# Joined waits ahead of the decay and step-size products, and 62 of each 64 columns in the long products

**Profile.** The page is one execution under the profiler, slowest core; times in us unless marked ns, Lnnn a source line. Parts: engine busy times, 40 slices in busy tenths (PEclk is TensorE's granted clock), DMA queues, the critical chain, the costliest instruction groups (busy, mean ns, idle before and its releaser), DMA issues.

```text
span 1066.1 us, 36058 instructions
## 1 busy us (share of the span) xinstructions
PE 936.5 (88%) x15878; PEld 545.9 (51%) x15878; DVE 781.5 (73%) x1672; ACT 594.9 (56%) x1038; POOL 141.6 (13%) x90
## 2 busy tenths in 40 slices
PE   3677799999999999999999999999999999998754
PEld 2354655646464554646464554646465564645211
DVE  1527679696878869596877969697877969696633
ACT  1225357484756657484756747475756748474422
POOL 1102111111112111111111101111211111110000
PEclk9569899999999999999999999999999999999968
DMA  3000032331514133241514133241513233150533
GB/s 128 1 22 2 22 97 66 103 89 36 156 32 137 46 95 78 65 127 33 160 29 123 48 107 81 60 132 33 160 28 114 53 108 85 27 146 19 153 89 89
DMA packets 68700, 84.78 MB, mean 80 GB/s; under 512 B 18624, under 2 KB 35008, under 8 KB 68544
## 3 DMA queue, kind: packets, MB, share of 16 engines
q1 hardware_dynamic: 68544, 82.47, 27.8%
HBM read 77.87 MB, written 4.59 MB: 77 GB/s over the span
## 4 chain that ended last, share of the span: by engine, by line
PE 46%; DVE 26%; issue 11%; ACT 10%; POOL 4%; DMA 2%; DVEq 0%; POOLq 0%; SPq 0%; ACTq 0%
PE psum L422 9%; DVE hid L1435 7%; PE psum L772 6%; PE psum L386 5%; PE psum L779 3%; POOL st L363 3%; ACT hid L1061 3%; DVE Y L1317 3%; PE psum L661 2%; DVE NA L1303 2%; PE psum L700 2%; PE psum L616 2%; PE psum L690 2%; PE psum L595 1%; PE psum L610 1%
## 5 line engine op out<-in xcount | busy, mean ns | idle before, releaser
L1061 ACT ACTIVATE hid<-psum,rest 128x512 f32<-128x512 f32 x256 | 165.8, 687 | 97.0 <-PE psum L772 69.0
L1435 DVE TENSOR_TENSOR hid<-hid,gate_in 128x512 f32<-128x512 f32 x256 | 166.6, 684 | 20.9 <-DMA gate_in<-gate_rows 12.2
L772 PE MATMUL psum<-xnT,w_up 64*128 64x512 f32 x512 | 145.4, 645 | 13.3 <-ACT hid L1061 13.3
L779 PE MATMUL psum<-hid,rest 128*64 128x512 f32 x512 | 137.6, 615 | 13.3 <-DVE hid L1435 11.7
L363 POOL TENSOR_TENSOR st<-st,first 128x8 f32<-128x8 f32 x32 | 58.1, 1816 | 493.7 <-DVE st L1174 493.7
L1317 DVE TENSOR_TENSOR Y<-psum,rest 128x512 f32<-128x512 f32 x80 | 54.9, 687 | 32.8 <-PE psum L595 32.8
L1012 ACT COPY X<-psum 128x512 f32<-128x512 f32 x64 | 37.5, 586 | 67.5 <-PE psum L610 67.5
L595 PEld LDWEIGHTS psum<-X,NA 64*64 64x64 f32 x2560 | 46.1, 138 | 47.8 <-ACT X L1012 26.2
L772 PEld LDWEIGHTS psum<-xnT,w_up 64*128 64x128 f32 x512 | 39.1, 187 | 53.9 <-ACT hid L1061 47.2
L1208 DVE SCALAR_TENSOR_TENSOR xm<-delta,first,x1T 128x512 f32<-128x512 f32 x96 | 66.1, 745 | 0.0
L1327 DVE COPY sa<-psum 128x128 f32<-128x128 f32 x64 | 18.7, 292 | 61.8 <-PE psum L661 61.8
(11 more groups left out here) (200 smaller groups left out, 2041.4 us busy)
## 6 DMA issues: line engine op xcount, KB each, us to landing
gate_in<-gate_rows SPq DMA_DIRECT2D x128, 512.0 KB, 5.1
xin<-in_x SPq DMA_DIRECT2D x16, 512.0 KB, 4.2
out<-y SPq DMA_DIRECT2D x64, 62.0 KB
front<-in_front SPq DMA_DIRECT2D x1, 865.0 KB, 5.9
rest<-in_rest SPq DMA_DIRECT2D x1, 601.0 KB, 6.9
w_up<-in_up SPq DMA_DIRECT2D x1, 512.0 KB, 7.7
gate_rows<-gateT SPq DMA_DIRECT2D x32, 16.0 KB
first<-in_first SPq DMA_DIRECT2D x1, 336.0 KB, 4.4
```

Of the source, the lines that this page charges most:

```text
L772: mm(bank[4 + a][:], w_up[dup[a], e, :], xnT[dup[a], :], start=True, stop=True).then_inc(S["up_done"], 1)
L779: last = mm(bank[7][dup[a], :], w_down[:, e, :], hid[:, e % 2, a, :], start=False, stop=(e == EXPERTS - 1), skip_group_check=True)
L1061: activation(hid[:, e % 2, a, :], bank[4 + a][:], ACT.Gelu, bias=b_up[:, e:e + 1]).then_inc(S["act_done"], 1)
L1435: tt(hid[:, e % 2, a, :], hid[:, e % 2, a, :], gate_in[:, e % GATE_SLOTS, a, :], ALU.mult).then_inc(S["weighted"], 1)
```

**Old kernel.**

| | before |
|---|---|
| median of three runs | 1063.82 us |
| profiled execution: time, span | 1067.89 us, 1066.1 us |
| TensorE busy (products) | 936.5 us, 88% |
| VectorE busy | 781.5 us, 73% |
| ScalarE busy | 594.9 us, 56% |
| GpSimd busy | 141.6 us, 13% |
| mean granted TensorE clock | 0.964 |
| chain of waits | TensorE 46%, VectorE 26%, issue 11%, ScalarE 10%, GpSimd 4%, DMA 2% |

**Reference program.**

```python
xr, xw, xk, xv, xa, xg = [x + delta * x_mix[i] for i in range(6)]
r = xr @ W_r
w = DECAY_SCALE * jax.nn.sigmoid(jnp.tanh(xw @ A_w) @ B_w + b_w)   # decay
k = xk @ W_k
a = jax.nn.sigmoid(xa @ A_a @ B_a + b_a)                           # step size
g = jax.nn.sigmoid(xg @ A_g) @ B_g
...
for e in range(E):                                                  # E = 8
    h = jax.nn.gelu(jnp.einsum('bsd,dh->bsh', xn, W1[e]) + b1[e], approximate=False)
    y_e = jnp.einsum('bsh,hd->bsd', h, W2[e]) + b2[e]
    y = y + y_e * w_full[..., e, None]
```

**Change tried.** The waits for the mix for a and the mix for k are moved ahead of the decay product before them. A view `filled` takes the first 62 of each 64 columns, and the long products, their evictions, the weighting by gates and the scaling ahead of the scan go through it. Tiles whose unused columns are read later are cleared once at the start: three more on GpSimd, four on VectorE. The order of the products and of the groups stays.

```diff
+        def filled(t):
+
+            return t.rearrange("p (g t) -> p g t", t=HALF)[:, :, 0:CHUNK]
...
-            for tile in (delta[:], hT[:], NA[:], gate[:], table_seat[:]):
+            for tile in (delta[:], hT[:], table_seat[:], sig_w[:], kk2[:], NA[:], gate[:], ffnT[:]):
...
                 pe.wait_ge(S["mix_w"], nth(q, "mix_w"))
-                for r in range(2):
-                    last = mm(bank[2][dup[1 - r], :], block(W_W1, r), xm[dup[r], M_W, :], start=True, stop=True)
-                last.then_inc(S["w1_proj"], 1)
                 pe.wait_ge(S["mix_a"], nth(q, "mix_a"))
                 for r in range(2):
-                    last = mm(bank[3][dup[r], :], w_a[dup[r], dup[r]], xm[dup[r], M_A, :], start=True, stop=True)
+                    last = mm(filled(bank[2][dup[1 - r], :]), block(W_W1, r), filled(xm[dup[r], M_W, :]), start=True, stop=True)
+                last.then_inc(S["w1_proj"], 1)
+                for r in range(2):
+                    last = mm(filled(bank[3][dup[r], :]), w_a[dup[r], dup[r]], filled(xm[dup[r], M_A, :]), start=True, stop=True)
                 last.then_inc(S["a_proj"], 1)
...
                 pe.wait_ge(S["w1_act"], nth(q, "w1_act"))
-                for r in range(2):
-                    last = mm(bank[2][dup[1 - r], :], block(W_W2, r), low_w[dup[r], :], start=True, stop=True)
-                last.then_inc(S["w2_proj"], 1)
                 pe.wait_ge(S["mix_k"], nth(q, "mix_k"))
                 for r in range(2):
-                    last = mm(bank[0][dup[r], :], block(W_K, r), xm[dup[r], M_K, :], start=True, stop=True)
+                    last = mm(filled(bank[2][dup[1 - r], :]), block(W_W2, r), filled(low_w[dup[r], :]), start=True, stop=True)
+                last.then_inc(S["w2_proj"], 1)
+                for r in range(2):
+                    last = mm(filled(bank[0][dup[r], :]), block(W_K, r), filled(xm[dup[r], M_K, :]), start=True, stop=True)
                 last.then_inc(S["k_proj"], 1)
...
-                    mm(bank[4 + a][:], w_up[dup[a], e, :], xnT[dup[a], :], start=True, stop=True).then_inc(S["up_done"], 1)
+                    mm(filled(bank[4 + a]), w_up[dup[a], e, :], filled(xnT[dup[a], :]), start=True, stop=True).then_inc(S["up_done"], 1)
...
-                    last = mm(bank[7][dup[a], :], w_down[:, e, :], hid[:, e % 2, a, :], start=False, stop=(e == EXPERTS - 1),
+                    last = mm(filled(bank[7][dup[a], :]), w_down[:, e, :], filled(hid[:, e % 2, a, :]), start=False, stop=(e == EXPERTS - 1),
                               skip_group_check=True)
...
-                activation(low_w[:], bank[2][:], ACT.Tanh).then_inc(S["w1_act"], 1)
+                activation(filled(low_w), filled(bank[2]), ACT.Tanh).then_inc(S["w1_act"], 1)
...
-                activation(hid[:, e % 2, a, :], bank[4 + a][:], ACT.Gelu, bias=b_up[:, e:e + 1]).then_inc(S["act_done"], 1)
+                activation(filled(hid[:, e % 2, a, :]), filled(bank[4 + a]), ACT.Gelu, bias=b_up[:, e:e + 1]).then_inc(S["act_done"], 1)
...
-                tt(hid[:, e % 2, a, :], hid[:, e % 2, a, :], gate_in[:, e % GATE_SLOTS, a, :], ALU.mult).then_inc(
+                tt(filled(hid[:, e % 2, a, :]), filled(hid[:, e % 2, a, :]), filled(gate_in[:, e % GATE_SLOTS, a, :]), ALU.mult).then_inc(
                     S["weighted"], 1)
...
+            for tile in (kT[:], aT[:], rT[:], gT[:]):
+                last = nc.vector.memset(tile, 0.0)
+            last.then_inc(zeroed, 1)
             dve.wait_ge(first_loaded, 16)
```

More of the change, by code:

```diff
@@ L489, in project_g @@
                 for a in range(2):
-                    mm(bank[2 + a][:], w_g1[dup[a], :], xm[dup[a], M_G, :], start=True, stop=True).then_inc(S["g1_proj"], 1)
+                    mm(filled(bank[2 + a]), w_g1[dup[a], :], filled(xm[dup[a], M_G, :]), start=True, stop=True).then_inc(S["g1_proj"], 1)
             @of_quad
@@ L510, in read_and_bias @@
                     for r in range(2):
-                        last = mm(bank[1][dup[r], :], block(W_R, r), xm[dup[r], M_R, :], start=True, stop=True)
+                        last = mm(filled(bank[1][dup[r], :]), block(W_R, r), filled(xm[dup[r], M_R, :]), start=True, stop=True)
                     last.then_inc(S["r_proj"], 1)
@@ L519, in read_and_bias @@
                     for r in range(2):
-                        mm(bank[7][dup[1 - r], :], b_down[dup[r], :], gateT[dup[r], :], start=True, stop=False,
+                        mm(filled(bank[7][dup[1 - r], :]), b_down[dup[r], :], filled(gateT[dup[r], :]), start=True, stop=False,
                            skip_group_check=True)
@@ L527, in projections_3 @@
                 for a in range(2):
-                    last = mm(bank[0][dup[a], :], w_g2[:], sig_g[:, a, :], start=True, stop=True)
+                    last = mm(filled(bank[0][dup[a], :]), w_g2[:], filled(sig_g[:, a, :]), start=True, stop=True)
                 last.then_inc(S["g2_proj"], 1)
@@ L944, in projected_w @@
                 act.wait_ge(S["w2_proj"], nth(q, "w2_proj"))
-                activation(sig_w[:], bank[2][:], ACT.Tanh, scale=0.5, bias=half(B_W)).then_inc(S["w_act"], 1)
+                activation(filled(sig_w), filled(bank[2]), ACT.Tanh, scale=0.5, bias=half(B_W)).then_inc(S["w_act"], 1)
             @of_quad
@@ L949, in square_k @@
                 act.wait_ge(S["k_proj"], nth(q, "k_proj"))
-                activation(kk2[:], bank[0][:], ACT.Square, scale=v(K_K)).then_inc(S["kk_sq"], 1)
+                activation(filled(kk2), filled(bank[0]), ACT.Square, scale=v(K_K)).then_inc(S["kk_sq"], 1)
             @of_quad
@@ L954, in projected_a @@
                 act.wait_ge(S["a_proj"], nth(q, "a_proj"))
-                activation(aT[:], bank[3][:], ACT.Tanh, scale=0.5, bias=half(B_A)).then_inc(S["a_act"], 1)
+                activation(filled(aT), filled(bank[3]), ACT.Tanh, scale=0.5, bias=half(B_A)).then_inc(S["a_act"], 1)
             @of_quad
@@ L959, in projected_k @@
                 act.wait_ge(S["k_proj"], nth(q, "k_proj"))
-                copy(kT[:], bank[0][:]).then_inc(S["k_act"], 1)
+                copy(filled(kT), filled(bank[0])).then_inc(S["k_act"], 1)
             @of_quad
@@ L964, in projected_g @@
                 act.wait_ge(S["g1_proj"], nth(q, "g1_proj", a + 1))
-                activation(sig_g[:, a, :], bank[2 + a][:], ACT.Tanh, scale=0.5).then_inc(S["g1_act"], 1)
+                activation(filled(sig_g[:, a, :]), filled(bank[2 + a]), ACT.Tanh, scale=0.5).then_inc(S["g1_act"], 1)
             @of_quad
@@ L969, in projected_r @@
                 act.wait_ge(S["r_proj"], nth(q, "r_proj"))
-                copy(rT[:], bank[1][:]).then_inc(S["r_act"], 1)
+                copy(filled(rT), filled(bank[1])).then_inc(S["r_act"], 1)
             @of_quad
@@ L985, in move_g @@
                 act.wait_ge(S["g2_proj"], nth(q, "g2_proj"))
-                activation(gT[:, q % 2], bank[0][:], ACT.Identity, scale=0.5, bias=g_bias[:]).then_inc(S["g2_act"], 1)
+                activation(filled(gT[:, q % 2]), filled(bank[0]), ACT.Identity, scale=0.5, bias=g_bias[:]).then_inc(S["g2_act"], 1)
             @of_quad
@@ L1065, in move_ffn @@
                 act.wait_ge(S["down_done"], nth(q, "down_done"))
-                copy(ffnT[:], bank[7][:]).then_inc(S["ffn_ready"], 1)
+                copy(filled(ffnT), filled(bank[7])).then_inc(S["ffn_ready"], 1)
             def iteration(i):
@@ L1142, in _ @@
             act.wait_ge(first_loaded, 16)
-            act.wait_ge(zeroed, 1)
+            act.wait_ge(zeroed, 2)
             for i in range(QUADS + 2):
@@ L1217, in decay_scan @@
                 dve.wait_ge(S["w_act"], nth(q, "w_act"))
-                ts(sig_w[:], sig_w[:], 0.5, 0.5, ALU.mult, ALU.add).then_inc(S["sig_ready"], 1)
+                ts(filled(sig_w), filled(sig_w), 0.5, 0.5, ALU.mult, ALU.add).then_inc(S["sig_ready"], 1)
                 dve.wait_ge(S["sig_ready"], nth(q, "sig_ready"))
@@ L1541, in _ @@
             ts(vec_half[:], vec, 0.5, None, ALU.mult).then_inc(w_built, 1)
-            dve.wait_ge(zeroed, 1)
+            dve.wait_ge(zeroed, 2)
             for i in range(QUADS + 2):
```

**Predicted.** TensorE, VectorE and ScalarE were taken to bound in turns (46%, 26%, 10% of the chain of waits). 1063.8 + 11.5 - 6.5 = 1068.8, taken as 1068.5 us, 8 times in 10 between 1062.5 and 1072.5.

**Effect.** New time over old: 1.0057, so slower.

| | before | after |
|---|---|---|
| ratio after to before, 16 runs of each | 1 | 1.0057, 95% interval 1.0037 to 1.0078 |
| median of 16 runs | 1063.8 us | 1072.18 us |
| profiled execution: time, span | 1067.89 us, 1066.1 us | 1074.23 us, 1072.4 us |
| TensorE busy (products) | 936.5 us, 88% | 921.5 us, 86% |
| VectorE busy | 781.5 us, 73% | 779.2 us, 73% |

The kernel became slower by 0.57%, which is 6.1 us of 1063.8 (3.9 to 8.3), although TensorE, VectorE and ScalarE all have less to do. Single executions of one kernel spread by about 1%, the longer ones mostly at a lower mean granted clock of TensorE (after: 1065.19 us at 0.972, 1076.24 us at 0.960), so kernels are compared here by the ratio and by the interval from one group to the next, and not by two medians, which lie 8.4 us apart here.

What follows compares the result with a forecast made beforehand.

Steps and rivals of the forecast that it cites:

- three outcomes with a chance: Whole kernel time: faster by over 0.5% with chance 0.09, within 0.5% 0.50, slower by over 0.5% 0.41.
- The decay product waits for the fourth mix instead of the second: TensorE, first decay product: held until VectorE's mix for a, starting 0.72 us later per group, 11.5 us over 16 groups.
- The 0.72: Predicted delay in us of the decay product in each group: from 514.65 to about 515.37.
- The delay goes on: After the decay product: tanh and second decay product also 0.72 us later; a little may fall into idle time, hence 1068.5.
- The rival: VectorE's queued weighting work absorbs the second decay product's delay until the scan: about 1057.5 us; no chance of its own.
- The second joined wait: Ahead of the second decay product: costs nothing, mix for k done at about 516.0, before the tanh ends at 516.36.
- The step-size product no longer runs while ScalarE works on the tanh: TensorE during the tanh: step-size product runs beside the decay product instead, so nothing fills the gap.
- The columns save 6.5 us: Long products, Gelu evictions and gate weightings with 496 instead of 512 columns: 6.5 us saved, not the full 8 us.
- the share of 24% of the chain: Estimated part of the chain of waits on column-shortened work: 19% listed, 24% with rarer long products and their evictions.
- 1.3%: Saving assumed per shortened instruction, from VectorE additions: 675 ns with 496 columns against 684 with 512, not 3.1%.
- The clearing at the start costs nothing: Start of the kernel: the added clearing lies beside the first loads; no time was added for it.

**Why the prediction was right, and where its sizes were off.**

The prediction was 1068.5 us, between 1062.5 and 1072.5: 11.5 us lost by the joined wait, 6.5 us won by the columns. The kernel took 1.0057 times the time before, 1069.9 us of 1063.8 (1067.7 to 1072.1). Of the three outcomes with a chance, slower by over 0.5% came, by a small margin; it had 0.41, and within 0.5% had 0.50. The main cause of the loss is the joined wait ahead of the first decay product, which holds that product until VectorE has made the fourth mix. Joining the waits alone made the kernel 1.0135 times as long (1.0095 to 1.0175), the 62 columns alone 0.9938 times (0.9903 to 0.9972), and with only the first of the two waits put back ahead of the step-size product the changed kernel took 0.9950 times the time before (0.9920 to 0.9980). From group to group the joined wait costs 0.78 us in the changed kernel, 12.5 us over the 16 groups, and the columns give back 0.41 us, 6.6 us.

- The decay product waits for the fourth mix instead of the second: right in kind, too small in size. It was put at 0.72 us for each group. With the two waits joined alone it measured 0.82 us, 13.1 us over 16 groups and not 11.5; between the changed kernel and the same kernel with both waits put back it was 0.85 us at this product, which starts 0.03 us earlier among the shorter ones. This is the term that was mis-sized. The 0.72 set a product's start (514.65) against a weight load's start (515.37); weight load against weight load it was 515.37 - 514.62 = 0.75 us. The other 0.07 us is what the decay product comes later after the mix than the step-size product did.
- The delay goes on, with "a little" of it falling into idle time: right. With the waits alone joined, the tanh, the second product, the key norms (VectorE's first step that waits for what follows from that product) and the residual addition each came 0.82 us later, and the interval between groups grew by 0.81 us, so next to nothing was absorbed. Among the shorter products of the changed kernel, the 0.85 us had become 0.79 us at the addition and 0.78 us in the interval (60.67 us, against 59.89 us with both waits put back), so 0.07 us in each group fell into idle time.
- The rival, that VectorE has weighting work queued and sets the pace, so that the delay is swallowed: it falls. VectorE finished that work and then waited for the key norms 0.98 us in one group of the changed kernel, where it had waited 0.22 us in the kernel before, and 21.9 us in all, where it had been 8.2.
- The second joined wait, for the mix for k ahead of the second decay product, costs nothing: right. In the changed kernel with the first wait put back, the second decay product was released by the tanh 16 times out of 16, and the interval was 59.90 us, against 59.89 us with both put back.
- The step-size product no longer runs while ScalarE works on the tanh: right, and the gain of running four products together is nil, since TensorE then only waits for the tanh. The Trainium skill, page "TensorE: Matmul & The Clock Gate", section "Part 3: Packing small matmuls — row/col tiling", says that products on different tiles of the array run at the same time. The traces agree: the tanh starts 1.09 us after the decay product with four products of 496 columns and 1.08 us with two, 1.12 us with four of 512 columns and 1.11 us with two.
- The columns save 6.5 us: measured 6.6 us (0.41 us for each of 16 groups, with the columns alone). That the two agree so well is in part luck, as the step to it was rougher than the sum: the share of 24% of the chain was an estimate, and the saving of each instruction was not 1.3%. One weighting went from 684 to 667 ns, 2.5%, where 1.3% had been read from another instruction of 496 columns, one that reads another memory; the Gelu went from 687 to 675 ns, 1.7%. No instruction of VectorE or ScalarE that lost 16 of its 512 columns gained the whole 3.1%. At 17 ns for 16 columns, 496 columns would be 527 of the weighting's 667 ns, an estimate by proportion from these two durations; the rest would not depend on the columns. The Trainium skill, page "VectorE: DVE Perf Modes", section "The TRN2 errata — SBUF-src ops pay a fixed extra latency per instruction", speaks of a fixed cost for each instruction. By its rule for float32 additions, (N+151)/0.96 ns, the weighting, a multiplication, would lose 17 ns by 16 columns, from 691 to 674 ns, an estimate from that page. The trace agrees on the 17 ns; the durations themselves, 684 and 667 ns, are 7 ns shorter, and the measurement decides.
- The clearing at the start costs nothing: the first addition of the convolution starts at 21.42 us before and at 21.46 us after.

**What to carry to other kernels.**

Before two waits are joined so that small products run side by side, look at who produces the later operand and what stands behind the earlier product: here the decay product, with the long chain behind it, was tied to the operand of the step-size product, which had started 0.75 us after it, and that product, which had filled the time of the tanh, lost its place. If two products are to start together, first bring their operands together; with the mix for a moved up one place, the decay product started 0.67 us earlier and the interval between groups fell from 60.67 to 60.02 us, although the whole time (1.0026 times that of before, 0.9999 to 1.0054) did not show it clearly. When a change has two parts, time each alone: 0.81 us lost and 0.41 us won in each group looked like a small loss of 0.37 us, and the part that wins 0.6% by itself was hidden in it.

**What the runs showed of the hardware that had not been expected.**

TensorE's granted clock can fall to its lower level in the middle of the steady stretch: in the changed kernel with the mix for a moved ahead of the mix for g it was 0.50 for 6.80 us, after 7 us in which TensorE was busy for 5.07, and the interval between groups was 64.73 us there and 60.02 us in the median. In that kernel the mean clock of ten runs lay between 0.955 and 0.970, and its time was 1.0026 times that of before (0.9999 to 1.0054) although its groups followed each other 0.28 us faster than before. Of six profiled runs of these kernels, one had a mean clock of 0.77 from 24 to 75 us and reached its third decay product at 146.82 us; the other five had 0.56 to 0.63 and reached it at 151.16 to 153.22 us, and among these five the clock of that stretch does not put them in order (0.56 at 151.45 us, 0.60 at 153.22 us). A total that differs by half a per cent is therefore best read beside the interval of the steady stretch.
